# Cross-attention with score products on halves of the rows and one ring of banks

## The diff under test

The cross-attention gets a function of its own. Each head takes 32 rows (a row for the maximum, then three parts of eight), so two heads fill a row group of 64, and every score product runs over 64 rows; products of the lower and the upper group follow each other. Queries are copied twice, with alternate heads zeroed by a `parity` column. The maximum goes into the query source before it is turned, as one more turn ("S"), and the broadcast of it by VectorE goes. Maxima products, turned keys, queries, shifted queries, turned values and the output projection share one ring of three banks. Each copy by ScalarE stands in the key tile of its turn.

```diff
+def cross_attention(nc, xs, norm, w, b, q_hi, q_lo, kv_dram, wo, bo, consts, identf):
+
+    name = "ca"
+    TASKS = B * G1
+    NI = QT * NCH * HG
...
+    PAIRS = NI // 2
+    FIRST, LAST_PAIR = {}, {}
+    left = iter(range(PAIRS))
+    for kt in range(KT):
+        FIRST[kt] = next(left)
+        if kt in (2, 6, 10):
+            LAST_PAIR[kt] = next(left)
+    assert next(left, None) is None
+    KEYS_AT = {2: 0, 4: 1, 6: 2, 8: 3}
+    SHIFTED_KT, VALUES_KT, ATTENTION_KT, PROJECT_KT, QUERY_KT = 0, 1, 3, 5, 10
+    def closes(s):
+        return s >= 1 and (s - 1) % G1 == G1 - 1
+    RING = []
+    for s in range(-3, TASKS):
+        for kt in range(KT):
+            if 0 <= s + 2 < TASKS:
+                RING += [("M", s + 2, 2 * FIRST[kt]), ("M", s + 2, 2 * FIRST[kt] + 1)]
+            if kt == SHIFTED_KT and 0 <= s + 1 < TASKS:
+                RING.append(("S", s + 1))
+            if kt == VALUES_KT and s >= 1:
+                RING.append(("O", s - 1))
+            if kt in KEYS_AT and s + 3 < TASKS:
+                RING.append(("K", s + 3, KEYS_AT[kt]))
+            if kt == QUERY_KT and s + 3 < TASKS:
+                RING.append(("Q", s + 3))
+            if kt == ATTENTION_KT and closes(s):
+                RING.append(("A", s - 1))
+            if kt == PROJECT_KT and closes(s):
+                RING.append(("P", s - 1))
+            if kt in LAST_PAIR and 0 <= s + 2 < TASKS:
+                RING += [("M", s + 2, 2 * LAST_PAIR[kt]), ("M", s + 2, 2 * LAST_PAIR[kt] + 1)]
+    RING += [("O", TASKS - 1), ("A", TASKS - 1), ("P", TASKS - 1)]
+    AT_RING = {u: i for i, u in enumerate(RING)}
+    BY_DVE = ("M", "O", "P")
+    DVE_DONE = {u: sum(v[0] in BY_DVE for v in RING[:i + 1]) for i, u in enumerate(RING)}
+    ACT_DONE = {u: i + 1 - DVE_DONE[u] for i, u in enumerate(RING)}
+    NRING = 3
...
+        KX = sb("KX", [P, G1, KT * P], F32R)
+        QM = sb("QM", [P, 2, 2, LQ], F32R)
+        QS = sb("QS", [P, 2, 2, LQ], F32R)
+        pT = sb("pT", [P, 3, 1024])
+        st = [ctx.enter_context(nc.psum_tensor(f"{name}_st{i}", [P, 1024], F32)) for i in range(2)]
+        ring = [ctx.enter_context(nc.psum_tensor(f"{name}_ring{i}", [P, 512], F32)) for i in range(NRING)]
+        pO = ctx.enter_context(nc.psum_tensor(f"{name}_pO", [P, 512], F32))
...
+        def product(m):
+            return m // (NCH * HG), m // HG % NCH, m % 2 * 2 + m // 2 % 2
...
+            def take(use):
+                i = AT_RING[use]
+                if i >= NRING:
+                    before = RING[i - NRING]
+                    if before[0] in BY_DVE:
+                        pe.wait_ge(r_dve, DVE_DONE[before])
+                    else:
+                        pe.wait_ge(r_act, ACT_DONE[before])
+                return bank(use)
+
+            def turn_keys(t, i):
+                if not 0 <= t < TASKS:
+                    return
+                pe.wait_ge(keys_ready, t // 2 + 1)
+                to = take(("K", t, i))
+                for n, kt in enumerate(range(TG * i, min(TG * i + TG, KT))):
+                    wd = kw(kt)
+                    last = nc.tensor.transpose(to[:, n * P:n * P + wd],
+                                               ksrc[0:wd, t // 2 % 2, kt, t % 2 * HG:t % 2 * HG + HG, :].rearrange("p j r -> p (j r)"),
+                                               identf[0:wd, 0:wd])
+                last.then_inc(r_mm, 1)
+
...
+            def maxima_products(t, pair):
+                if not 0 <= t < TASKS:
+                    return
+                for m in (2 * pair, 2 * pair + 1):
+                    qt, c, j = product(m)
+                    rows = slice(64 * (j // 2), 64 * (j // 2) + 64)
+                    if m == 0:
+                        pe.wait_ge(r_act, ACT_DONE["Q", t])
+                    to = take(("M", t, m))
+                    nc.tensor.matmul(to[:, 0:CH], QM[rows, t % 2, j % 2, qt * P:(qt + 1) * P],
+                                     KX[rows, t % G1, CSTART[c]:CSTART[c] + CH], start=True, stop=True).then_inc(r_mm, 1)
+
+            def key_scores(t, kt):
+                if not 0 <= t < TASKS:
+                    return
+                i = unit(t, kt)
+                if kt == 0:
+                    pe.wait_ge(r_act, ACT_DONE["S", t])
+                if i >= 2:
+                    pe.wait_ge(ex, i - 1)
+                wd = kw(kt)
+                for hp in range(2):
+                    rows = slice(64 * hp, 64 * hp + 64)
+                    last = nc.tensor.matmul(st[i % 2][0:wd, hp * 512:(hp + 1) * 512], KX[rows, t % G1, kt * P:kt * P + wd],
+                                            QS[rows, t % 2].rearrange("p v q -> p (v q)"), start=True, stop=True)
+                last.then_inc(st_mm, 1)
+
+            def values(t, kt):
+                if t < 0:
+                    return
+                i = unit(t, kt)
+                pe.wait_ge(ex, i + 1)
+                if kt == 0:
+                    pe.wait_ge(v_ready, t // 2 + 1)
+                    if t:
+                        pe.wait_ge(o_ev, t)
+                wd = kw(kt)
+                for j in range(HG):
+                    last = nc.tensor.matmul(pO[32 * j:32 * j + 32, 0:LQ], V[0:wd, t // 2 % 2, kt, t % 2 * HG + j, :],
+                                            pT[0:wd, i % 3, j * LQ:(j + 1) * LQ], start=kt == 0, stop=kt == KT - 1)
+                last.then_inc(pv, 1)
+
...
+            for s in range(-3, TASKS):
+                if s == 0:
+                    key_scores(0, 0)
+                    key_scores(0, 1)
+                for kt in range(KT):
+                    maxima_products(s + 2, FIRST[kt])
+                    if s >= 0:
+                        if kt + 2 < KT:
+                            key_scores(s, kt + 2)
+                        else:
+                            key_scores(s + 1, kt + 2 - KT)
+                    values(s, kt)
+                    if kt == SHIFTED_KT:
+                        turn_queries(s + 1, "S")
+                    if kt == VALUES_KT and s >= 1:
+                        turn_values(s - 1)
+                    if kt in KEYS_AT:
+                        turn_keys(s + 3, KEYS_AT[kt])
+                    if kt == QUERY_KT:
+                        turn_queries(s + 3, "Q")
+                    if kt == ATTENTION_KT and closes(s):
+                        turn_output(s - 1)
+                    if kt == PROJECT_KT and closes(s):
+                        project_output(s - 1)
+                    if kt in LAST_PAIR:
+                        maxima_products(s + 2, LAST_PAIR[kt])
...
+            def probabilities(t, kt):
+                if t < 0:
+                    return
+                i = unit(t, kt)
+                act.wait_ge(st_mm, i + 1)
+                nc.scalar.activation(pT[0:kw(kt), i % 3, :], st[i % 2][0:kw(kt), :], ACT.Exp).then_inc(ex, 1)
+
+            def keys_copy(t, i):
+                if not 0 <= t < TASKS:
+                    return
+                act.wait_ge(r_mm, filled(("K", t, i)))
+                lo, hi = TG * i * P, min(TG * (i + 1) * P, LK)
+                nc.scalar.copy(KX[:, t % G1, lo:hi], bank(("K", t, i))[:, 0:hi - lo]).then_inc(r_act, 1)
+
+            def shifted_copy(t):
+                if not 0 <= t < TASKS:
+                    return
+                act.wait_ge(r_mm, filled(("S", t)))
+                for v in range(2):
+                    last = nc.scalar.activation(QS[:, t % 2, v, :], bank(("S", t))[:, 0:LQ], ACT.Copy, scale=parity[:, v:v + 1])
+                last.then_inc(r_act, 1)
+
...
+            for s in range(-3, TASKS):
+                for kt in range(KT):
+                    probabilities(s, kt)
+                    if kt == 0 and s >= 1:
+                        values_copy(s - 1)
+                    if kt == SHIFTED_KT:
+                        shifted_copy(s + 1)
+                    if kt in KEYS_AT:
+                        keys_copy(s + 3, KEYS_AT[kt])
+                    if kt == QUERY_KT:
+                        queries_copy(s + 3)
+                    if kt == ATTENTION_KT and closes(s):
+                        output_copy(s - 1)
...
+            def maxima(t, pair):
+                if not 0 <= t < TASKS:
+                    return
+                for m in (2 * pair, 2 * pair + 1):
+                    qt, c, j = product(m)
+                    dve.wait_ge(r_mm, filled(("M", t, m)))
+                    nc.vector.reduce_max(mxc[:, t % 2, qt, j, c:c + 1], bank(("M", t, m))[:, 0:CH], AX.X).then_inc(r_dve, 1)
+                    if m == NI - 1:
+                        g = t % G1
+                        dve.wait_ge(r_dve, DVE_DONE["M", t, m])
+                        nc.vector.tensor_reduce(qsrc[:, t // G1 % 2, :, HG * g:HG * (g + 1), 0], mxc[:, t % 2], AX.X, ALU.max,
+                                                negate=True).then_inc(m_neg, 1)
+
...
-        layer1_attention(nc, "ca", xs, (w1("ln2_g"), w1("ln2_b")), [w1("ca_wq")], [w1("ca_bq")], q_hi, q_lo, None, kv_dram,
```

(240 more changed lines are left out.)

## What the kernel has to compute

```python
B, LX, LY = 8, 256, 1601; E, H, HD = 128, 16, 8
h = _ln(x, ln2_g, ln2_b)
q = (h @ ca_wq + ca_bq).reshape(Bx, Lx, H, HD) * HD ** -0.5
k = (y @ ca_wk + ca_bk).reshape(Bx, Ly, H, HD)
v = (y @ ca_wv + ca_bv).reshape(Bx, Ly, H, HD)
q, k = _apply_rope(q, cos[:Lx], sin[:Lx]), _apply_rope(k, cos[:Ly], sin[:Ly])
s = jnp.einsum('blhd,bmhd->bhlm', q, k)
a = jnp.einsum('bhlm,bmhd->blhd', jax.nn.softmax(s, -1), v).reshape(Bx, Lx, E)
x = x + (a @ ca_wo + ca_bo)
```

## The kernel as it stood

| | |
|---|---|
| time, median of 3 | 2971.64 us (2959.24 to 2985.28) |
| span of the profiled execution | 2971.3 us |
| TensorE busy | 2821.5 us (95%) |
| VectorE busy | 2008.0 us (68%) |
| ScalarE busy | 1687.3 us (57%) |
| GpSimd busy | 329.2 us (11%) |
| 2360 to 2860 us: TensorE, VectorE, ScalarE busy | 479.05, 386.51, 296.12 us |
| granted TensorE clock, 2360 to 2860 us | 0.98 |

### Its profile

The page is one execution under the profiler, slowest core; times in us unless marked ns, Lnnn a source line. Parts: engine busy times, 40 slices in busy tenths (PEclk is TensorE's granted clock), DMA queues, the critical chain, the costliest instruction groups (busy, mean ns, idle before and its releaser), DMA issues. The chain is left out here.

```text
span 2971.3 us, 60230 instructions
## 1 busy us (share of the span) xinstructions
PE 2821.5 (95%) x20328; PEld 2090.1 (70%) x20328; DVE 2008.0 (68%) x4113; ACT 1687.3 (57%) x4020; POOL 329.2 (11%) x488
## 2 busy tenths in 40 slices
PE   7999999999999999999999994996999999999998
PEld 6888888888888887888888883664555555555554
DVE  5666665666665665666666667777887877788772
ACT  4555655565555555555555552664465656566565
POOL 1101002002002002002002004222111111011100
PEclk9999999999999999999999997998999999999999
DMA  2010000100100100100100000001000000000000
GB/s 73 10 33 6 28 15 5 39 4 5 39 4 5 39 4 7 39 4 6 39 4 8 27 0 15 1 0 34 24 24 2 23 24 1 24 24 23 2 1 23
DMA packets 34769, 51.03 MB, mean 17 GB/s; under 512 B 4200, under 2 KB 31216, under 8 KB 32624
## 3 DMA queue, kind: packets, MB, share of 16 engines
q1 hardware_dynamic: 34672, 49.61, 5.1%
HBM read 26.53 MB, written 14.68 MB: 14 GB/s over the span
## 5 line engine op out<-in xcount | busy, mean ns | idle before, releaser
L636 DVE TENSOR_REDUCE mx<-S 128x1 f32<-128x402 f32 x1024 | 572.5, 572 | 409.6 <-PE S L348 407.5
L532 ACT ACTIVATE prob<-S,negm 128x402 f32<-128x402 f32 (+1 forms) x1024 | 604.6, 594 | 249.2 <-DVE negm L639 247.8
L1375 DVE TENSOR_REDUCE ca_mxc<-ca_mb 128x1 f32<-128x402 f32 x960 | 539.4, 574 | 167.4 <-PE ca_mb L1161 137.7
L439 PE MATMUL tb<-identf,prob 128*128 128x128 f32 (+1 forms) x3328 | 503.4, 274 | 4.8 <-ACT prob L532 4.8
L439 PEld LDWEIGHTS tb<-identf,prob 128*128 128x128 f32 (+1 forms) x3328 | 407.7, 140 | 83.4 <-issue 24.2
L1335 ACT ACTIVATE ca_pT<-ca_st 128x1024 f32<-128x1024 f32 (+1 forms) x416 | 421.6, 1034 | 75.6 <-PE ca_st L1178 75.3
L346 PE MATMUL S<-cTh,qh 128*128 128x402 f32 x1024 | 427.9, 418 | 10.6 <-ACT prob L532 6.6
L540 ACT COPY pT<-tb 128x512 f32<-128x512 f32 (+1 forms) x512 | 215.5, 421 | 380.0 <-PE tb L439 380.0
L645 DVE COPY pT<-tb 128x512 f32<-128x512 f32 x512 | 349.1, 682 | 112.1 <-PE tb L439 112.1
L372 PE MATMUL pO<-pT,V 128*64 128x256 f32 (+1 forms) x3328 | 399.7, 385 | 0.0
L1161 PE MATMUL ca_mb<-ca_KX,ca_QX 128*128 128x402 f32 x960 | 377.5, 409 | 20.4 <-issue 17.8
(11 more groups left out here) (224 smaller groups left out, 3202.8 us busy)
## 6 DMA issues: line engine op xcount, KB each, us to landing
kv_scratch<-kv SPq DMA_DIRECT2D x8, 1664.0 KB, 6.7
ca_kvb<-kv_scratch SPq DMA_DIRECT2D x8, 1664.0 KB, 6.9
Mr<-M SPq DMA_DIRECT2D x64, 128.0 KB, 2.0
ctx_tok<-in_ctx SPq DMA_DIRECT2D x8, 768.0 KB
out<-xs SPq DMA_DIRECT2D x4, 256.0 KB, 2.3
wq_sb<-in_L_xattn_wq SPq DMA_DIRECT2D x1, 512.0 KB, 3.8
wk_sb<-in_L_xattn_wk SPq DMA_DIRECT2D x1, 512.0 KB, 4.6
wv_sb<-in_L_xattn_wv SPq DMA_DIRECT2D x1, 512.0 KB, 5.1
```

What stands on the lines that cost most here:

```text
L439: last = nc.tensor.transpose(tb[g % 2][0:w, i * P:(i + 1) * P], prob[:, k % 2, kt * P:kt * P + w], identf[:])
L532: nc.scalar.activation(prob[:, k % 2, c * CH:c * CH + CH - lo], S[:, c, lo:CH], ACT.Exp, bias=negm[:, k % 2:k % 2 + 1], accum_out=dens[:, ...
L636: nc.vector.reduce_max(mx4[:, k % 2, c:c + 1], S[:, c, 0:CH], AX.X).then_inc(mx_c, 1)
L1375: nc.vector.reduce_max(mxc[:, g % 2, qt, j, c:c + 1], bank[:, 0:CH], AX.X).then_inc(c_red, 1)
```

## Expected

ScalarE was to bound the cross-attention step: 17.2 us of work, 8.2 idle at six copies and about 1 of other waits make 26.4 us, 0.3 more in about 29 steps: +9 us, 2981 us, 8 times in 10 between 2885 and 3035.

## Measured

Change in run time: +7.2%.

The changed kernel takes 3186.68 us (median of 4 runs) against 2974.69 us for the kernel before: a ratio of 1.0724, interval 1.0681 to 1.0767. It is 212 us slower, and outside the range of the prediction.

A forecast was written before the change was run, and what follows sets the result against it.

The forecast's parts named there:

- The sum for the step: Cross-attention step: ScalarE's work 17.2 us, six idle stretches 8.2, other waits about 1; together 26.4 us, 0.3 more than before.
- The overlap of half-row products: TensorE in cross-attention: if halves overlap, scores cost about 0.25 us a pair and maxima half, taking 7 us off.
- The lock of the two engines: Cross-attention: ScalarE idles at six copies a step while TensorE does scores, values and turns; 1.2 to 1.5 us each, together 8.2.
- The granted clock: TensorE in cross-attention: no clock term was given; 26.4 us a step in about 29 full steps, +9 us.
- The rival: Cross-attention: half-row products don't overlap, six idle stretches grow 0.21 us each; 27.7 us a step, 3018 us; no own chance given.
- The other way: Cross-attention: the ring lets VectorE run without the stalls; 21 us a step, 2825 us; no own chance given.
- Prologue and tail have the same work: Prologue and tail of the kernel: same work as before; no change in time was counted for them.

## Looking back

### Why the prediction was wrong

The forecast was 26.4 us a step and 2981 us in all; the changed kernel took 33.3 us a step on average and 3186.68 us. The sum for the step failed in two terms: it priced everything at TensorE's full clock, and it made ScalarE's waits for TensorE's turns too short.

The main cause is the place of ScalarE's copies. In the changed kernel ScalarE copies a turned group of keys or queries right behind the exponential of the tile in which TensorE turns it, and TensorE turns it behind that tile's scores and value products, which wait for that exponential. Each engine stands still for the other, six times in a step (called the lock below). With the copies alone moved one tile later the kernel took 2887.76 us instead of 3186.68, and a step 23.1 us on average instead of 33.3. The half rows don't make the lock: with every score product over all rows and the copies in their place, an ordinary step took 31.6 us at a clock of 1.00, against 24.7 us in the kernel before.

- **The overlap of half-row products** was forecast, and holds: two maxima products in 0.28 us, where one took 0.27 (1.9 times as fast), and two score products in 0.33 in place of 0.46 (1.4 times). The page "TensorEngine Tiling (Array Packing)" of the Trainium skill, section "Performance Considerations", gives two row tiles for products over at most 64 rows; the trace agrees for the first pair and shows less for the second.
- **The lock of the two engines** was forecast, and was sized too small: "1.2 to 1.5 us, together 8.2" of ScalarE's waits for six copies in a step, measured 11.0 at nearly full clock (2.0 for a full key group). The sum counted only the work that follows the exponential in program order. But when the exponential ends, TensorE is still at the values of the tile before and the maxima between them, about 0.4 us: the exponential ended near 2723.93 us, the scores behind it started at 2724.35. So the step at full clock, as the run with useless products in TensorE's waits has it, is 28.3 us for an ordinary step and 29.1 on average, not 26.4.
- **The granted clock** was left out, and here the sum failed most. "26.4 us ... in about 29 full steps" took for granted that TensorE stays at 2.4 GHz. In the changed kernel the mean clock of the steps is 0.77, and a step's time follows it: 28.25 us at 0.97, 38.01 us at 0.59. With useless products in TensorE's waits the clock was 0.99 and the kernel took 3074.19 us: of 200 us lost in 28 steps, 118 are the clock. The other 82 are what the lock costs beyond what the change saves; with the copies late, the 28 steps are 85 us shorter than in the kernel before. At half clock a turn and the products ahead of it cost nearly twice as much (1.04 us for a turn in place of 0.59), ScalarE waits up to 5.2 us for them, and TensorE then waits for ScalarE again. The trace of the kernel before already had a sign of this: its 26.1 us a step are a mean of about 24.7 at full clock, 26.6 for a closing batch, and four steps of 30.4 to 32.3 us at 0.89 to 0.94, in which TensorE stood idle for 4 to 5 us and ran at half clock just behind it.
- **The rival** that the halves don't overlap (27.7 us a step, 3018 us) did not happen, and it was priced too low as well. With products over all rows (and the upper two heads' own scores left out) the step is 31.6 us and the kernel 3152.68 us: more work for TensorE, a full clock, and 1% less time than with the overlap.
- **The other way** (no lock, VectorE as the limit, 21 us a step, 2825 us) is nearer to the kernel with late copies: 22.5 us in an ordinary step, 2887.76 us in all. But TensorE is the fuller engine there, with 21.35 us against VectorE's 17.2. The forecast took 7 us off TensorE; its busy time in an ordinary step fell by 3.3 us (24.66 to 21.35).
- **"Prologue and tail have the same work"** hid a further 14 us: the first of the 28 steps starts at 2149.85 us in place of 2135.56. With late copies it starts at 2139.26, so most of this goes with the copies too.

The clock falls while TensorE alternates between bursts and waits of up to 1.7 us. The Trainium skill, "TensorE: Matmul & The Clock Gate", section "A second HAM failure mode: psum-queue depth-cycling", describes a kernel whose short idle times between groups of products make the clock swing between two levels. The trace agrees as to the swing: 0.97 in one step, 0.59 in another with the same instructions. That short waits are enough for it no run here shows, since the kernel with full rows had them at a full clock.

What stays open is what in TensorE's work holds the clock. The kernel with full rows waited as long at the exponential and kept 1.00 in its steps; half rows kept 0.99 once the waits were filled with useless products, or made short by late copies; only half rows together with open waits brought it to 0.77. Late copies with full rows were not run, so how much the overlap adds to the 2.6% that late copies gain on the kernel before is not shown.

### What to carry to other kernels

Where one engine's copy stands right behind an instruction that the producer of the copied data also waits for, put the copy an instruction later, or the two engines take turns. When a change takes work off TensorE, look at what its idle time becomes before the gain is counted: read the granted clock step by step, and price a step at both levels. A cheap test is to fill the waits with useless products: if the kernel gets faster and the granted clock rises, part of the loss was the clock.

### What the hardware showed unexpectedly

- Sixteen useless products in each step made the kernel faster, from 1.0724 to 1.0369 times the kernel before.
- Doing the score products on all rows, without overlap (the upper two heads' own scores left out), was no slower than the overlap while ScalarE's copies stood in the turn's tile: 1.0631 against 1.0724 times the kernel before, at a clock of 1.00 against 0.77 in the steps.
- TensorE's clock fell to half in stretches whose longest single wait for an exponential was 1.7 us; steps with the same instructions took from 28.2 to 38.0 us.
